# Forward transform folded at half a step: four 128x128 matrices, with time blocks two and four read in reversed order

### What does this kernel compute?

```python
Q = (queries @ wq).reshape(Bv, Lv, H, Dh).transpose(0, 2, 3, 1)
K = (keys @ wk).reshape(Bv, Lv, H, Dh).transpose(0, 2, 3, 1)
V = (values @ wv).reshape(Bv, Lv, H, Dh).transpose(0, 2, 3, 1)
corr = jnp.fft.irfft(jnp.fft.rfft(Q, axis=-1) * jnp.conj(jnp.fft.rfft(K, axis=-1)), n=Lv, axis=-1)
top_vals, top_idx = jax.lax.top_k(corr, 6)
w = jax.nn.softmax(top_vals, axis=-1)
...
out = out + w[..., i, None] * rolled      # V rolled by the i-th lag
...
out = out.transpose(0, 2, 1, 3).reshape(Bv, Lv, D_MODEL)
return out @ wo
...
x = x + xattn(layernorm(x), ctx, ctx, wq, wk, wv, wo)
x = x + ffn(layernorm(x), w1, b1, w2, b2, wr, br)
```

### Which lines change?

Blocks two and four of x (for the transform), of the context, and rows of wo in the same blocks are laid in reversed order on the host, so that a second fold splits the odd frequencies as well as the even ones. A spectrum bank is then filled by four matmuls with 128x128 matrices; before, two had 128 columns and two had 256. The fold grows from six 256-element results to eight: VectorE does it in four operations of 512 elements, through the buffer corr, GpSimd in two of 512 and four of 256 (before: two of 512 and two of 256). The VectorE folds end with a wait of that engine for its own result. The residual is still loaded from x in its own order.

```diff
--- before.py
+++ after.py
@@ -41,7 +41,7 @@
 
 COLS = {}
 _at = 0
-for _name, _n in [("F_AA", P), ("F_AB", P), ("F_B", 2 * D), ("G_RE", D), ("G_IE", D), ("G_RO", D), ("G_IO", D),
+for _name, _n in [("F_EVEN_RE", P), ("F_EVEN_IM", P), ("F_ODD_RE", P), ("F_ODD_IM", P), ("G_RE", D), ("G_IE", D), ("G_RO", D), ("G_IO", D),
                   ("IDENT", P), ("BLOCK", P), ("TRI", P), ("ONES", P), ("IOTA16", DH), ("LAG0", 1), ("NOTDC", 1),
                   ("EXPERT", E), ("REGION", NI * E), ("TOKEN", B * NI), ("TILE", NT)]:
     COLS[_name] = (_at, _at + _n)
@@ -55,7 +55,11 @@
 
 
 
-def xattn_ffn_kernel(nc, x, ctx_in, wq, wk, wv, wo, w1, b1, w2, b2, wr, br, consts, out):
+SUM_EVEN, SUM_ODD, DIF_EVEN, DIF_ODD = range(4)
+SPECTRUM = [(SUM_EVEN, "F_EVEN_RE"), (DIF_EVEN, "F_EVEN_IM"), (DIF_ODD, "F_ODD_RE"), (SUM_ODD, "F_ODD_IM")]
+
+
+def xattn_ffn_kernel(nc, x, x_mirrored, ctx_mirrored, wq, wk, wv, wo, w1, b1, w2, b2, wr, br, consts, out):
     with ExitStack() as stack:
         at = [16512]
 
@@ -279,7 +283,7 @@
             def load_x(b):
                 if b >= 2:
                     sp.wait_ge(s_fx, b - 1)
-                sp.dma_start(xn[:, b % 2, :, :], x[b].rearrange("(i p) d -> p i d", p=P)).then_inc(s_xin[b % 2], 16)
+                sp.dma_start(xn[:, b % 2, :, :], x_mirrored[b].rearrange("(i p) d -> p i d", p=P)).then_inc(s_xin[b % 2], 16)
 
             def load_residual(b):
                 if b >= 2:
@@ -291,7 +295,7 @@
                 if b >= 2:
                     sp.wait_ge(s_fc, b - 1)
                     sp.wait_ge(s_cwo, 2 * (b - 1))
-                sp.dma_start(cs[:, b % 2, :, :], ctx_in[b].rearrange("(i p) d -> p i d", p=P)).then_inc(s_cin[b % 2], 16)
+                sp.dma_start(cs[:, b % 2, :, :], ctx_mirrored[b].rearrange("(i p) d -> p i d", p=P)).then_inc(s_cin[b % 2], 16)
 
             fwd = COLS["G_RE"][0]
             load_x(0)
@@ -384,10 +388,10 @@
                 if b:
                     pool.wait_ge(s_dfull, use_of["front", b - 1, 1] + 1)
                 c = cs[:, b % 2, :, :]
-                step(nc.gpsimd.tensor_tensor(fct[:, :, :], c[:, 0:2, :], c[:, 2:4, :], ALU.add))
-                nc.gpsimd.tensor_tensor(fc[:, 2:4, :], c[:, 0:2, :], c[:, 2:4, :], ALU.subtract)
-                nc.gpsimd.tensor_tensor(fc[:, 0, :], fct[:, 0, :], fct[:, 1, :], ALU.add)
-                step(nc.gpsimd.tensor_tensor(fc[:, 1, :], fct[:, 0, :], fct[:, 1, :], ALU.subtract))
+                for op, total, difference in ((ALU.subtract, SUM_ODD, DIF_ODD), (ALU.add, SUM_EVEN, DIF_EVEN)):
+                    step(nc.gpsimd.tensor_tensor(fct[:, :, :], c[:, 0:2, :], c[:, 2:4, :], op))
+                    nc.gpsimd.tensor_tensor(fc[:, total, :], fct[:, 0, :], fct[:, 1, :], ALU.add)
+                    step(nc.gpsimd.tensor_tensor(fc[:, difference, :], fct[:, 0, :], fct[:, 1, :], ALU.subtract))
                 nc.gpsimd.memset(mhalf[:, :, :], -0.5).then_inc(s_fc, 1)
 
             def cross_spectrum(b):
@@ -742,17 +746,24 @@
                     last = v.bn_aggr(m[:, i, :], st[:, i, :])
                 last.then_inc(done, 1)
 
+            folding = corr[:, :, :].rearrange("p c (i d) -> p (c i) d", i=2)
+
+            def fold(dst, a, done, n):
+
+                v.tensor_tensor(folding[:, 0:2, :], a[:, 0:2, :], a[:, 2:4, :], ALU.add)
+                step(v.tensor_tensor(folding[:, 2:4, :], a[:, 0:2, :], a[:, 2:4, :], ALU.subtract))
+                v.tensor_tensor(dst[:, SUM_EVEN:SUM_ODD + 1, :], folding[:, 0:4:2, :], folding[:, 1:4:2, :], ALU.add)
+                v.tensor_tensor(dst[:, DIF_EVEN:DIF_ODD + 1, :], folding[:, 0:4:2, :], folding[:, 1:4:2, :],
+                                ALU.subtract).then_inc(done, 1)
+                dve.wait_ge(done, n)
+
             def fold_ctx_early(b):
 
                 dve.wait_ge(s_cin[b % 2], 16 * (b // 2 + 1))
                 if b:
                     dve.wait_ge(s_fc, b)
                     dve.wait_ge(s_dfull, use_of["front", b - 1, 1] + 1)
-                c = cs[:, b % 2, :, :]
-                step(v.tensor_tensor(fc[:, 2:4, :], c[:, 0:2, :], c[:, 2:4, :], ALU.subtract))
-                step(v.tensor_tensor(corr[:, :, 0:D], c[:, 0:2, :], c[:, 2:4, :], ALU.add))
-                v.tensor_tensor(fc[:, 0, :], corr[:, 0, 0:D], corr[:, 1, 0:D], ALU.add)
-                v.tensor_tensor(fc[:, 1, :], corr[:, 0, 0:D], corr[:, 1, 0:D], ALU.subtract).then_inc(s_fc, 1)
+                fold(fc, cs[:, b % 2, :, :], s_fc, b + 1)
 
             def stats_x(b):
                 dve.wait_ge(s_xin[b % 2], 16 * (b // 2 + 1))
@@ -762,11 +773,7 @@
                 dve.wait_ge(s_xn, b + 1)
                 if b:
                     dve.wait_ge(s_dfull, use_of["front", b - 1, 3] + 1)
-                a = xn[:, b % 2, :, :]
-                step(v.tensor_tensor(fx[:, 2:4, :], a[:, 0:2, :], a[:, 2:4, :], ALU.subtract))
-                step(v.tensor_tensor(a[:, 0:2, :], a[:, 0:2, :], a[:, 2:4, :], ALU.add))
-                v.tensor_tensor(fx[:, 0, :], a[:, 0, :], a[:, 1, :], ALU.add)
-                v.tensor_tensor(fx[:, 1, :], a[:, 0, :], a[:, 1, :], ALU.subtract).then_inc(s_fx, 1)
+                fold(fx, xn[:, b % 2, :, :], s_fx, b + 1)
 
             def split_w2(k):
                 dve.wait_ge(s_w2hi, k + 1)
@@ -1157,12 +1164,8 @@
                     for c in range(DC):
                         bank = take_bank(use_of["front", b, 2 * src + c])
                         w = slice(c * P, (c + 1) * P)
-                        quarters = bank[:, 0:2 * P].rearrange("p (r h n) -> p r h n", r=2, h=2)
-                        mm(quarters[:, :, 0, :], f[:, 0, w], const("F_AA"), start=True, stop=True)
-                        mm(quarters[:, :, 1, :], f[:, 1, w], const("F_AB"), start=True, stop=True)
-                        for k in range(2):
-                            last = mm(bank[:, 2 * P:4 * P], f[:, 2 + k, w],
-                                      const("F_B")[:, k * D:(k + 1) * D], start=(k == 0), stop=(k == 1))
+                        for k, (part, matrix) in enumerate(SPECTRUM):
+                            last = mm(bank[:, k * P:(k + 1) * P], f[:, part, w], const(matrix), start=True, stop=True)
                         last.then_inc(s_dfull, 1)
 
             def project(b):
@@ -1416,18 +1419,20 @@
     def put(name, a):
         lo, hi = COLS[name]
         c[:, lo:hi] = a
-    t = np.arange(P)[:, None]
-    half = np.arange(P // 2)[None, :]
-
     def wave(t, k):
         return 2 * np.pi * ((t * k) % L) / L
-    im = -np.sin(wave(t, 4 * half))
-    im[:, 0] = np.cos(wave(t[:, 0], L // 2))
-    put("F_AA", np.concatenate([np.cos(wave(t, 4 * half)), im], 1))
-    put("F_AB", np.concatenate([np.cos(wave(t, 4 * half + 2)), -np.sin(wave(t, 4 * half + 2))], 1))
-    odd = 2 * np.arange(P)[None, :] + 1
-    put("F_B", np.concatenate([f for k in range(2) for f in (np.cos(wave(t + k * P, odd)), -np.sin(wave(t + k * P, odd)))], 1))
-    even = np.concatenate([4 * half[0], 4 * half[0] + 2])[:, None]
+
+    def half_wave(t, k):
+        return np.pi * (((2 * t + 1) * k) % (2 * L)) / L
+    t = np.arange(P)[:, None]
+    even, odd = 2 * np.arange(P)[None, :], 2 * np.arange(P)[None, :] + 1
+    put("F_EVEN_RE", np.cos(half_wave(t, even)))
+    im = -np.sin(half_wave(t, even))
+    im[:, 0] = np.sin(half_wave(t[:, 0], L // 2))
+    put("F_EVEN_IM", im)
+    put("F_ODD_RE", np.cos(half_wave(t, odd)))
+    put("F_ODD_IM", -np.sin(half_wave(t, odd)))
+    even = even.T
     tau = np.arange(TS)[None, :]
     re, im = 2 / L * np.cos(wave(tau, even)), -2 / L * np.sin(wave(tau, even))
     re[0], im[0] = 1 / L, np.cos(wave(tau[0], L // 2)) / L
@@ -1450,7 +1455,7 @@
     return c.astype(np.float32)
 
 
-_INS = ["x", "ctx_1024", "L0_xattn_wq", "L0_xattn_wk", "L0_xattn_wv", "L0_xattn_wo", "L0_ffn_w1", "L0_ffn_b1",
+_INS = ["x", "x_mirrored", "ctx_1024", "L0_xattn_wq", "L0_xattn_wk", "L0_xattn_wv", "L0_xattn_wo", "L0_ffn_w1", "L0_ffn_b1",
         "L0_ffn_w2", "L0_ffn_b2", "L0_ffn_wr", "L0_ffn_br"]
 
 
@@ -1462,6 +1467,14 @@
     nc = _bacc.Bacc("TRN2", target_bir_lowering=False, num_devices=1)
     arrays, args = {}, []
     laid = dict(inputs)
+
+    def mirrored(a):
+        a = _np.array(a, copy=True).reshape(-1, 2, P, D)
+        a[:, 1] = a[:, 1, ::-1].copy()
+        return a
+    laid["x_mirrored"] = mirrored(inputs["x"]).reshape(B, L, D)
+    laid["ctx_1024"] = mirrored(inputs["ctx_1024"]).reshape(B, L, D)
+    laid["L0_xattn_wo"] = mirrored(inputs["L0_xattn_wo"]).reshape(D, D)
     for name in ("L0_xattn_wq", "L0_xattn_wk", "L0_xattn_wv"):
 
         laid[name] = _np.asarray(inputs[name]).reshape(D, HP, DC, DH).transpose(0, 2, 3, 1).reshape(D, D)
```

### What does the profiler show before the change?

The page is one execution under the profiler, slowest core; times in us unless marked ns, Lnnn a source line. Parts: engine busy times, 40 slices in busy tenths (PEclk is TensorE's granted clock), DMA queues, the critical chain, the costliest instruction groups (busy, mean ns, idle before and its releaser), DMA issues.

```text
span 383.3 us, 8188 instructions
## 1 busy us (share of the span) xinstructions
PE 348.8 (91%) x2463; PEld 325.0 (85%) x2464; DVE 255.0 (67%) x651; ACT 217.9 (57%) x438; POOL 174.9 (46%) x220
## 2 busy tenths in 40 slices
PE   7899999999899799576999999999999999998770
PEld 7788698688597699576999999999999999998660
DVE  4556689598798879589465655666656666577540
ACT  1533647536346394936666786666866668746320
POOL 3480712827547683175553345532355323553431
PEclk9999999999999899969899999999999999999896
DMA  8961354346234622024622233212322213311200
GB/s 276 391 211 54 105 192 164 112 165 194 84 110 141 206 73 84 30 98 102 131 52 27 44 55 55 42 27 39 55 50 42 31 24 41 43 20 22 25 4 0
DMA packets 25819, 34.69 MB, mean 91 GB/s; under 512 B 2976, under 2 KB 22336, under 8 KB 25792
## 3 DMA queue, kind: packets, MB, share of 16 engines
q0 software_dynamic: 7664, 12.67, 16.1%
q1 hardware_dynamic: 13776, 17.48, 14.1%
q10 hardware_dynamic: 4352, 4.20, 3.8%
HBM read 22.17 MB, written 12.56 MB: 91 GB/s over the span
## 4 chain that ended last, share of the span: by engine, by line
PE 77%; issue 6%; POOL 4%; DVE 4%; DMA 4%; ACT 2%; SPq 0%; POOLq 0%; DVEq 0%; ACTq 0%
PE banks L1377 9%; PE banks L1378 9%; PE banks L1379 9%; PE banks L1361 8%; PE banks L1362 8%; PE banks L1363 8%; PE banks L1189 7%; PE banks L1164 3%; PE banks L1212 3%; PE banks L1337 2%; PE banks L1358 2%; PE banks L1359 2%; POOL rows_by_expert L414 1%; DMA ctx_ring<-in_ctx 1%; PE banks L1202 1%
## 5 line engine op out<-in xcount | busy, mean ns | idle before, releaser
L995 DVE TENSOR_TENSOR hidden_lo<-hidden,hidden_hi 128x512 fp32r<-128x512 f32 (+1 forms) x76 | 50.4, 674 | 50.8 <-ACT hidden_hi L620 50.8
L1361 PE MATMUL banks<-xhat_hi,w1hi 128*128 128x256 f32 x256 | 75.1, 293 | 9.9 <-issue 9.9
L1377 PE MATMUL banks<-w2hi,hidden_hi 128*128 x280 | 78.8, 281 | 1.2 <-DVE hidden_lo L995 1.2
L1378 PE MATMUL banks<-w2lo,hidden_hi 128*128 x280 | 79.2, 283 | 0.0
L1379 PE MATMUL banks<-w2hi,hidden_lo 128*128 x280 | 79.2, 283 | 0.0
L463 POOL TENSOR_TENSOR y_gated<-y_shifted,gates_tile 128x256 f32<-128x256 f32 x35 | 30.8, 880 | 96.0 <-DVE y_shifted L1012 92.5
L1362 PE MATMUL banks<-xhat_lo,w1hi 128*128 128x256 f32 x256 | 73.8, 288 | 0.0
L1363 PE MATMUL banks<-xhat_hi,w1lo 128*128 128x256 f32 x256 | 73.6, 288 | 0.0
L472 POOL DMA_INDIRECT out<-y_gated,tokens_tile x35 | 57.0, 1627 | 15.9 <-issue 15.9
L633 ACT ACTIVATE hidden<-banks,b_tile 128x256 f32<-128x256 f32 x128 | 53.3, 467 | 15.9 <-PE banks L1363 15.9
L1361 PEld LDWEIGHTS banks<-xhat_hi,w1hi 128*128 128x128 f32 x256 | 50.4, 197 | 10.3 <-issue 10.3
(11 more groups left out here) (216 smaller groups left out, 665.2 us busy)
## 6 DMA issues: line engine op xcount, KB each, us to landing
rows_in<-rows_by_expert SPq DMA_DIRECT2D x16, 261.0 KB, 3.6
w1raw<-in_L_ffn_w POOLq DMA_DIRECT2D x4, 1024.0 KB, 6.1
w_stage<-in_L_ffn_w ACTq DMA_DIRECT2D x16, 256.0 KB, 3.2
x_ring<-in_x SPq DMA_DIRECT2D x4, 512.0 KB, 5.6
ctx_ring<-in_ctx SPq DMA_DIRECT2D x4, 512.0 KB, 4.6
residual_ring<-in_x SPq DMA_DIRECT2D x4, 512.0 KB, 7.5
out<-residual_ring SPq DMA_DIRECT2D x4, 512.0 KB, 2.6
rows_by_expert<-blank_row SPq DMA_DIRECT2D x6, 261.0 KB, 4.3
```

Of the source, the lines that this page charges most:

```text
L995: v.tensor_tensor(hlo[:, r, two, 0:n], hs[:, two, 0:n], hhi[:, r, two, 0:n].bitcast(F32), ALU.subtract).then_inc(s_hlo, 1)
L1361: mm(dst, w1hi[:, r, c, w], xhi[:, r, c, :], start=(c == 0), stop=False)
L1377: mm(dst, hh, whi, start=(h == 0), stop=False)
L1378: mm(dst, hh, wlo, start=False, stop=False)
```

### How fast was the old version?

| | before |
|---|---|
| time, median of 3 runs | 383.79 us (383.74 to 384.29) |
| the profiled execution: time, span | 385.25 us, 383.3 us |
| TensorE matmul, busy | 348.8 us (91%) |
| VectorE, busy | 255.0 us (67%) |
| ScalarE, busy | 217.9 us (57%) |
| GpSimd, busy | 174.9 us (46%) |
| granted TensorE clock, mean | 0.969 |

### What happened to the run time?

The kernel now needs 1.4% more time.

| | before | after |
|---|---|---|
| time, median | 383.77 us (383.74 to 384.29) | 389.87 us (387.22 to 390.86) |
| the profiled execution: time, span | 385.25 us, 383.3 us | 390.64 us, 388.6 us |
| VectorE / GpSimd busy | 255.0 / 174.9 us | 263.7 / 180.1 us |
| granted TensorE clock, mean | 0.969 | 0.956 |

The change makes the kernel slower: ratio 1.0145, 95% interval 1.009 to 1.0199. Timed twice more, both times on one chip, it was 1.0112 (1.0085 to 1.0139) and 1.0129 (1.0094 to 1.0163). Its single executions lie up to 4.4 us apart (386.45 to 390.86 us), those of before in the same three series up to 3.4 us (382.04 to 385.41 us). Ratios and intervals are worked out from the fast executions alone (in the series of the first four experiments 3 of the 19 of the kernel before were slow), and so they are not exactly the quotients of the medians.

A forecast was written before the change was run, and what follows sets the result against it. TensorE was taken to bound the whole span, but the folds' slack to decide in the first 80 us; +2.6 - 0.2 + 0.3 = +2.7 us gave 386.5 us, range 384.2 to 388.4.

The forecast's parts named there:

- Less transform work, 7.0 us, 1.74 us for each batch: TensorE's transforms: four 128-column matmuls take 0.87 us for each spectrum bank, saving 0.44 us in each of 16 banks.
- Start, +2.6 us, because the x(0) fold, then GpSimd's fold, then the cross spectrum come later: Batches 0 and 1: x(0) fold 0.6 us later, GpSimd's fold 2.3 us longer; TensorE's cross-spectrum read moves to about 30.5.
- Batch 2 keeps 0.2 us: Batch 2: x(2) folded at about 52.5, so TensorE waits 1.5 us and keeps 0.2 of its 1.7 us saving.
- Batch 3: +1.9 to 2.3 us less 1.7 us, so +0.3 us: Batch 3: TensorE already waited for GpSimd's fold, which ends 1.9 to 2.3 us later, less 1.7 us saved.
- Behind this the work shifts whole: After batch 3's transform: work hangs on TensorE and shifts whole, so the sum of +2.7 us reaches the end.
- The rival of the forecast: Folds' added time hides in slack, batches 0, 1 and 3 above all; say 5 us gained, 379 us; chance of faster 0.09.
- VectorE and GpSimd slow each other: Batches 1 and 3: contention between the two engines' longer overlapping folds could add another microsecond.

The follow-up runs named there:

- the first four experiments: New matmuls alone (383.34 us), new folds alone (390.17), whole change with fillers at three waits (390.28), whole change with GpSimd's fold short (386.11); kernel before 384.56 us.

### Why the direction was right and the size too small

The forecast added 2.7 us: +2.6 us at the start, 0.2 us kept in batch 2, +0.3 us in batch 3, for 386.5 us. Measured were 389.87 us against 383.77, 6.1 us more. Two steps failed: the term of batch 3, which is +1.7 us even where the clock stays full, and the pricing of all work behind the new waits at TensorE's full clock, which was at half in part of it in some executions.

The main cause of the slowdown is the longer folds. In the first 85 us TensorE is released by VectorE and GpSimd, and the change gives those two more work and takes it from TensorE. Shown by runs that each changed one part: the old kernel with the new folds took 390.17 us against 384.56 for the kernel before beside it, nearly as far up as the whole change (389.87 against 383.77); the new matmuls with the old folds took 383.34. With only GpSimd's folds short again it took 386.11 (before: 384.56), with only VectorE's short 385.24 (before: 383.88). Each of the two brings back more than half of the loss. The parts nearly add up: the new matmuls -0.28%, VectorE's longer folds +0.79%, GpSimd's +0.71%, together +1.22%, where the whole change was measured at +1.12, +1.29 and +1.45%. That the two costs add fits folds that lie one behind the other on TensorE's way, though runs of two chips are compared here.

The steps, by an execution of the whole change in which the clock stayed full up to 148 us (386.45 us) and one in which it did not (390.64 us). Starts on TensorE, in us:

| | before | full clock | low stretches |
|---|---|---|---|
| inverse transform of batch 0 | 27.93 | 30.07 (+2.1) | 30.20 (+2.3) |
| projection of batch 1 | 31.49 | 33.63 (+2.1) | 35.45 (+4.0) |
| projection of batch 2 | 56.10 | 57.95 (+1.9) | 59.86 (+3.8) |
| transform of batch 3 | 77.14 | 82.14 (+5.0) | 84.04 (+6.9) |
| projection of batch 3 | 84.21 | 87.72 (+3.5) | 91.07 (+6.9) |

- "Less transform work, 7.0 us, 1.74 us for each batch": a little too large. The transforms of a batch took 5.24 us before and 3.75 us with four 128-column matmuls for each bank, both at the full clock and without a wait, 1.5 us less and 6.0 us for the four batches (rows below: before, then the change with fillers ahead of its first two waits). It was no gain where TensorE only came sooner to a wait; with the folds left old, the run took 1.2 us less, with an interval that just includes nothing.

```profile
49.14 0.39 PE L1161 MATMUL banks<-constants,folded_ctx 128*128 128x128 f32 x2
...
54.38 0.60 PE L1202 MATMUL banks<-constants,cross_spectrum 128*128 128x256 f32 x2
```

```profile
82.06 1.95 PE L1174 MATMUL banks<-constants,folded_ctx 128*128 128x128 f32 x16
83.95 2.02 PE L1174 MATMUL banks<-constants,folded_x 128*128 128x128 f32 x16
85.81 0.60 PE L1213 MATMUL banks<-constants,cross_spectrum 128*128 128x256 f32 x2
```

- "Start, +2.6 us, because the x(0) fold, then GpSimd's fold, then the cross spectrum come later": right, and 0.3 to 0.5 us too large. +2.1 to +2.3 us were measured. GpSimd's fold took 6.85 us against 5.03, 1.8 us more where 2.3 was forecast, and VectorE's fold of x of batch 1 beside it 4.84 us against 3.33.
- "Batch 2 keeps 0.2 us": right, 0.2 to 0.3 us; TensorE waited 1.1 to 1.2 us for the fold of x of batch 2, where 1.5 was forecast. What the step did not follow is VectorE itself: its two folds there made what stands behind them about 1.1 us later than TensorE's own shift. The delay went on by way of the other engines: the residual's moments, GpSimd's small operations on them, ScalarE's rows and behind these its exponentials, for which VectorE waited 1.35 us (0.16 before), then the products of batch 2 and GpSimd's cross spectrum.
- "Batch 3: +1.9 to 2.3 us less 1.7 us, so +0.3 us": mis-sized, the first step that failed. TensorE had been 1.9 us late at the projection of batch 2 and was 5.0 us late at the transform of batch 3, 3.15 us more, and with 1.5 us saved +1.7 us was left at full clock. GpSimd's fold took 7.1 us against 4.4, 2.65 us more: two more 256-element operations gave 1.8 us, and its 512-element operations rose from 1.27 to 1.6 us beside VectorE. The fold also began 0.5 us later than TensorE's shift, as GpSimd was held by the late products and no more by the load of the context. Before, it had been that load (row of the kernel before):

```profile
72.49 1.27 POOL L387 TENSOR_TENSOR folding_ctx<-ctx_ring 128x512 f32<-128x512 f32 x1 [0.72 <-DMA ctx_ring<-in_ctx]
```

- "Behind this the work shifts whole": right but for 0.7 us. At the full clock 2.1 - 0.3 + 1.7 = +3.5 us stand at 87.7 us, 2.9 us at the logits of batch 3 (146.5 us), and 2.8 us through the second phase (TensorE is at 354.4 us where it was at 351.6). Only 1.2 us are left in the span, because the execution of before had a low stretch at 359 to 363 us and this one had none there. That its time, 386.45 us, is all but the 386.5 us of the forecast is luck: batch 3 was taken 1.4 us too small, the start 0.5 us too large, and 0.7 us was lost on the way. It is also the best case of the kernel, not its median.
- The second step that failed is a term that the sum did not have: TensorE's clock. All work behind the new waits was priced at the full clock. In the execution of 390.64 us three low stretches of 3.4 us stand at 13, 30 and 85 us, right behind waits of 2.6, 1.95 and 3.1 us. The first was hidden by the wait for GpSimd's fold of context 1 (1.8 us of wait at full clock, 0.2 us here). The inverse transform took 5.25 us instead of 3.56, +1.7 us; the transform of batch 3 took 5.3 us instead of 3.85, +1.5 us. These two are nearly all of the 3.4 us between the two executions at the projection of batch 3. The end is 4.1 us apart, of which 2.7 us stood through the second phase and the rest is the low stretch that the execution of 386.45 us lacks at 360 us. This is shown for the one execution of 390.64 us, and the share of the clock in the median, 389 to 390 us, is open. An execution with fillers that had no low stretch before 73 us, and was 3.3 us late at the projection of batch 3, still took 389.08 us.

Keeping TensorE busy did not buy it back. With 8 matmuls added at each of the first two waits the low stretches at 13 and 30 us were gone and the projection of batch 1 began at 33.7 us, yet the median was 389.90 us against 389.07 for the change without them. Why is not shown. In the traced execution ScalarE waited 3.5 us for a load of w2 (2.0 to 2.3 us in every trace without fillers), TensorE waited 1.5 us for ScalarE, and a low stretch followed at 74 us; but by the projection of batch 3 that had cost nothing (87.54 us, against 87.72 us in the change's execution at full clock), since TensorE would have waited there for GpSimd's fold. Up to that fold the chain of the change runs over VectorE, ScalarE and GpSimd, so a stretch ahead of it is hidden. The time was lost behind it: 3.9 us later than before at the logits of batch 3, 3.8 us at the end.

The rival of the forecast, that the added fold time hides in slack for 379 us, fell: the folds' time showed on TensorE in every batch, and even with the folds left as they were the kernel took 383.3 us.

VectorE and GpSimd slow each other, as the forecast held possible: 0.69 us became up to 1.75 us, and 1.27 became 1.6 us. The Trainium skill ("SBUF — State Buffer", Who interferes with whom) says that a VectorE operation with two SBUF inputs and a GpSimd operation that reads SBUF contend for a shared port, and that the order of issue decides which of them blocks. The trace agrees that such operations lose time beside each other, the fold being two-input on both; which of the two blocked it does not show.

Open: in some executions a low stretch stands at 70 to 76 us with no wait of over 0.3 us right before it, and why a stretch falls behind a wait of 1.95 us in one execution and not in another of the same kernel was not found. By the Trainium skill ("TensorE: Matmul & The Clock Gate", What's actually happening) the point at which the chip looks is not tied to the kernel and so differs from run to run; that fits, but no run here shows it.

### What carries over to other kernels?

Work taken from the engine that is busiest on average is a gain only where that engine releases the others; where its next work is released by a helper, price the helper's added work in full, beside what else runs then, following each helper's own queue to the next batch and not only to the next wait. A transform folded once more moves work from TensorE to two engines that also slow each other: GpSimd's fold took 1.8 us more in batch 1 and 2.65 us more in batch 3, while of 6.0 us saved on TensorE 1.2 us came through even with short folds. Where a change adds waits of 2 to 3 us ahead of TensorE's work, widen the range for the clock: a low stretch behind such a wait cost 1.5 to 1.7 us here where other work hung on it, and nothing where a later wait hid it.

### What did the runs show of the hardware?

- A wait of TensorE of 2.5 to 2.6 us at 10 to 13 us was followed by a low-clock stretch in five of the six traces that had it (the matmuls alone, either fold short, two of three of the whole change); with waits of 0.8 to 1.75 us there, in the four others, none was.
- The same kernel on the same chip took from 386.45 to 390.61 us in six executions, at mean clocks between 0.973 and 0.956, and the order of times is nearly that of the clocks. In the other eight executions it is not: 387.10 and 387.22 us came at 0.958, 389.31 us at 0.970. The kernel before, with shorter waits, took from 383.31 to 385.41 us beside those six.
